# Layer two of a graph network: the last row of every block normalised by VectorE

### What does this kernel compute?

```python
h = jnp.maximum(_layernorm(x, axis=-1), 0.0)
x = x + _L0_gnn_ref(h, edge_index, W_self, b_self, W_neigh, b_neigh)
h = jnp.maximum(_layernorm(x, axis=-1), 0.0)
x = x + _L1_gnn_ref(h, edge_index)

def _L1_gnn_ref(x, edge_index):
    deg = jax.ops.segment_sum(jnp.ones_like(src, dtype=x.dtype), dst, num_segments=n)
    deg_inv_sqrt = jnp.where(deg > 0, deg ** (-0.5), 0.0)
    norm = deg_inv_sqrt[src] * deg_inv_sqrt[dst]
    msgs = x[src] * norm[:, None]
    out = jax.ops.segment_sum(msgs, dst, num_segments=n)
    return jax.nn.relu(out)
```

### Which lines change?

GpSimd's two instructions for the last row of an odd block are gone. VectorE does the same two for the last row of every block, after the block's selection matrix; ScalarE does ten rows in every block. TensorE waits for VectorE's row in every block, and a gather into a slot waits for the row that was read from it.

```diff
--- before.py
+++ after.py
@@ -134,13 +134,9 @@
             return 0
         return 1 if first(place(1, turn, off)[0], 2) else 2 * (off % 2 == 0)
 
-    def by_pool(off):
-
-        return off % 2 == 1
-
-    def pool_rows(turn, off):
-
-        return NB + turn * (RING[1] // 2) + (off + 1) // 2
+    def vector_rows(turn, off):
+
+        return NB + turn * RING[1] + off + 1
 
     def lots(turn, off):
 
@@ -593,30 +589,14 @@
                 if not first(i, RING[l]):
                     pool.wait_ge(h_ready[l], 2 * (i - RING[l]) + 2)
                     pool.sem_inc(idx_seen[l], 1)
-                    if l == 1 and by_pool(off):
-                        pool.wait_ge(row_ready, pool_rows(turn, off) - RING[1] // 2)
+                    if l == 1:
+                        pool.wait_ge(row_ready, vector_rows(turn, off) - RING[1])
                         pool.sem_inc(idx_seen[1], 1)
                     if l == 0:
                         pool.wait_ge(row_ready, i - RING[0] + 1)
                         pool.sem_inc(idx_seen[0], 1)
                 pool.wait_ge(idx_staged[l], turn * (RING[l] // LOT[l]) + off // LOT[l] + 1)
                 pool.sem_inc(idx_seen[l], 1)
-
-            def last_row1(turn, off):
-
-                i, s, _ = place(1, turn, off)
-                r = ROWS1 - 1
-                pool.wait_ge(norm_ready[1], lots(turn, off))
-                pool.sem_inc(idx_seen[1], 1)
-                if not first(i, HR[1]):
-                    pool.wait_ge(agg_ready, i - HR[1] + 1)
-                    pool.sem_inc(idx_seen[1], 1)
-                h = H[1][:, off % HR[1], DRAWS - 1, :]
-                nc.gpsimd.tensor_scalar(h, row(1, s, r), scale[:, s, r:r + 1], shift[:, s, r:r + 1],
-                                        ALU.mult, ALU.add).then_inc(row_scaled, 1)
-                pool.wait_ge(row_scaled, pool_rows(turn, off))
-                pool.sem_inc(idx_seen[1], 1)
-                nc.gpsimd.tensor_scalar(h, h, 0.0, None, ALU.max).then_inc(row_ready, 1)
 
             def last_row(turn, off):
 
@@ -661,8 +641,6 @@
                         pool.wait_ge(s_tab1, 2)
                         pool.sem_inc(idx_seen[1], 1)
                     factors(turn, off + 2, together(turn, off + 2))
-                if l == 1 and there(l, turn, off + 1) and by_pool(off + 1):
-                    last_row1(turn, off + 1)
                 gathers(l, turn, off + GATHER_AHEAD)
 
             def gathers(l, turn, off):
@@ -841,7 +819,7 @@
                 if together(turn, off + 2):
                     roots1(turn, off + 2, together(turn, off + 2))
                 if there(1, turn, off + 1):
-                    normalise(1, turn, off + 1, range(MID1, ROWS1 - by_pool(off + 1)))
+                    normalise(1, turn, off + 1, range(MID1, ROWS1 - 1))
 
             schedule(0, act, step0)
             act.wait_ge(s_disT, 1)
@@ -1006,8 +984,7 @@
                 i, _, _ = place(1, turn, off)
                 this, last = there(1, turn, off), there(1, turn, off - 1)
                 if this:
-                    if by_pool(off):
-                        pe.wait_ge(row_ready, pool_rows(turn, off))
+                    pe.wait_ge(row_ready, vector_rows(turn, off))
                     pe.wait_ge(h_ready[1], 2 * i + 2)
                     pe.wait_ge(sel_ready[1], i + 1)
 
@@ -1421,6 +1398,18 @@
                                 (DL, DL1)[l][:, :, bass.ds(i, 1)].to_broadcast([P, PAIRS, P]),
                                 ALU.is_equal).then_inc(sel_ready[l], 1)
 
+            def last_row1(turn, off):
+                i, s, _ = place(1, turn, off)
+                r = ROWS1 - 1
+                h = H[1][:, off % HR[1], DRAWS - 1, :]
+                dve.wait_ge(norm_ready[1], lots(turn, off))
+                if not first(i, HR[1]):
+                    dve.wait_ge(agg_ready, i - HR[1] + 1)
+                V.tensor_scalar(h, row(1, s, r), scale[:, s, r:r + 1], shift[:, s, r:r + 1], ALU.mult, ALU.add
+                                ).then_inc(row_scaled, 1)
+                dve.wait_ge(row_scaled, vector_rows(turn, off))
+                V.tensor_scalar(h, h, 0.0, None, ALU.max).then_inc(row_ready, 1)
+
             def scales1(turn, off, n):
                 i, s, _ = place(1, turn, off)
                 dve.wait_ge(factored, lots(turn, off))
@@ -1534,6 +1523,7 @@
                     inverses1(turn, off + 2, n)
                 if there(1, turn, off + 1):
                     select(1, turn, off + 1)
+                    last_row1(turn, off + 1)
                 if n:
                     scales1(turn, off + 2, n)
                     shifts1(turn, off + 2, n)
```

### What did one profiled run look like?

One profiled execution on the slowest core, in us unless ns is written; L12 is line 12 of the kernel. 1 busy time (PEld: TensorE's weight loads), 2 busy tenths in 40 slices (PEclk: granted clock), 3 DMA queues, 4 the chain that ended last, 5 costly groups with the idle time before them and its releaser, 6 DMA issues.

```text
span 1350.9 us, 30367 instructions
## 1 busy us (share of the span) xinstructions
PE 858.3 (64%) x9408; PEld 782.7 (58%) x9408; DVE 1039.3 (77%) x2896; ACT 1071.1 (79%) x2774; POOL 885.4 (66%) x1145
## 2 busy tenths in 40 slices
PE   1278888888888888888888890344333344333444
PEld 1278777787777877787887880333333333333343
DVE  7488878877878878888878754677777777777786
ACT  2288888888888888888888873878888778878897
POOL 4667666666666666666666407777777677777772
PEclk6689999999999999999999995565555655556565
DMA  5326565656656565656656425687887878778885
GB/s 186 105 72 191 166 188 163 191 167 169 187 163 190 165 191 164 180 177 177 181 174 193 135 105 187 183 242 229 249 239 231 244 235 232 237 242 229 242 277 199
DMA packets 82230, 259.38 MB, mean 192 GB/s; under 512 B 19986, under 2 KB 20356, under 8 KB 82116
## 3 DMA queue, kind: packets, MB, share of 16 engines
q1 hardware_dynamic: 58948, 210.86, 48.7%
q0 software_dynamic: 22400, 46.91, 14.5%
q10 hardware_dynamic: 768, 0.20, 0.1%
HBM read 152.93 MB, written 104.37 MB: 190 GB/s over the span
## 4 chain that ended last, share of the span: by engine, by line
ACT 36%; another core or an unknown queue 23%; PE 16%; DVE 13%; issue 11%; DMA 1%; DVEq 0%; ACTq 0%
ACT work L788 21%; PE p_O L1025 7%; ACT area L798 5%; DVE ST L1397 5%; ACT area L803 4%; PE p_T L1025 2%; PE p_O L962 2%; ACT p_O L788 2%; DVE area L1490 2%; ACT sd L760 1%; PE p_O L974 1%; PE p_T L912 1%; DVE work L1418 1%; DVE area L1459 1%
## 5 line engine op out<-in xcount | busy, mean ns | idle before, releaser
L788 ACT ACTIVATE work<-X,shift,scale 128x128 f32<-128x128 f32 x1323 | 540.9, 493 | 2.0 <-DVE shift L1434 1.8
L678 POOL DMA_INDIRECT X<-in_x,IDX x392 | 393.4, 1003 | 135.3 <-issue 103.2
L1397 DVE BATCH_NORM_STATS2 ST<-X 128x6 f32<-128x256 f32 x1176 | 406.2, 414 | 2.4 <-issue 0.5
L1025 PE MATMUL p_O<-work 32*128 32x128 f32 x1984 | 203.2, 432 | 310.9 <-remote 261.9
L1025 PEld LDWEIGHTS p_O<-work 32*128 32x128 f32 x1984 | 176.8, 321 | 330.5 <-issue 313.5
L678 POOL DMA_INDIRECT X<-x_table,IDX x294 | 289.1, 983 | 84.2 <-issue 82.7
L788 ACT ACTIVATE p_O<-X,shift,scale 128x128 f32<-128x128 f32 x496 | 201.7, 445 | 84.3 <-DVE area L1490 64.9
L1449 DVE TENSOR_TENSOR p_O<-p_O,rc 128x512 f32<-128x512 f32 x196 | 136.2, 695 | 134.8 <-remote 98.8
L962 PE MATMUL p_O<-wnT,area 128*128 128x128 f32 x1568 | 217.2, 282 | 0.0
L974 PEld LDWEIGHTS p_O<-wsT,area 128*128 128x128 f32 x1568 | 206.7, 192 | 7.8 <-issue 0.3
L974 PE MATMUL p_O<-wsT,area 128*128 128x128 f32 x1568 | 207.4, 275 | 0.0
(11 more groups left out here) (177 smaller groups left out, 1209.3 us busy)
## 6 DMA issues: line engine op xcount, KB each, us to landing
x_table<-area SPq DMA_DIRECT2D x98, 528.0 KB
X<-x_table SPq DMA_DIRECT2D x98, 528.0 KB
X<-in_x SPq DMA_DIRECT2D x98, 512.0 KB
out_x<-area SPq DMA_DIRECT2D x98, 512.0 KB
X<-in_x,IDX POOLq DMA_INDIRECT x392
X<-x_table,IDX POOLq DMA_INDIRECT x294
moved<-held SPq DMA_DIRECT2D x32, 12.2 KB
es<-in_src SPq DMA_DIRECT2D x1, 488.5 KB, 3.5
```

The source lines that it names most:

```text
L678: nc.gpsimd.indirect_dma_start(got(s)[:, k, 0:w], None, table, bass.IndirectOffsetOnAxis(ap=IDX[:, s, k:k + 1], axis=0)).then_inc(gathered ...
L788: last = nc.scalar.activation(o, row(l, s, r), ACT.Relu, bias=shift[:, s, r:r + 1], scale=scale[:, s, r:r + 1])
L1025: ends[half] = nc.tensor.matmul(outs1[p][g][:, c], SEL[1][q, p, part_of, :], H[1][q, p, draw, :], start=False, stop=(half == 1 and part_of ...
L1397: last = V.bn_stats(ST[:, s, r:r + 2, :].rearrange("p r k -> p (r k)"), pair.rearrange("p r c -> p c r"))
```

### What were the times without the change?

| what | value |
|---|---|
| time, median of 3 | 1353.98 us (1350.3 to 1354.61) |
| the profiled execution, its time | 1352.74 us |
| its span | 1350.9 us |
| PE, PEld busy | 858.3 us (64%), 782.7 us (58%) |
| DVE busy | 1039.3 us (77%) |
| ACT busy | 1071.1 us (79%) |
| POOL busy | 885.4 us (66%) |
| from 1000 to 1250 us, inside layer two: PE, DVE, ACT, POOL busy | 95.22, 191.60, 199.06, 179.89 us |
| the same stretch: granted clock of PE, DMA share | 0.55, 0.80 |

### Did it help?

The edit cost 3.5% of the run time.

The kernel became slower: 1401.16 us (median of 9 runs, 1396.05 to 1407.52) against 1354.29 us beside it (10 runs), a ratio of 1.0352, interval 1.0323 to 1.0381, or 47 us.

What follows compares the result with a forecast made beforehand. It took layer two's loop of ScalarE, TensorE and VectorE as the bound: 1.0 us added minus 0.4 saved a pair, 29 us over 48 pairs, a third counted, about 9 us, giving 1363 us, range 1316 to 1383.

Steps and rivals of the forecast that it cites:

- GpSimd is not what VectorE or ScalarE is seen to wait for, so I count nothing for it.: Layer two: GpSimd's removed multiply-add (453 ns) and maximum (927 ns), half as often as blocks, were credited with no time saved.
- The cost of VectorE's two passes: Layer two, between selection and second addition: two passes of about 0.25 us over 128 columns, some 0.5 us a block.
- the share of a third: Of the worst-case 29 us over 48 pairs, a third, about 9 us, was taken to show, part hiding in VectorE's waits.
- The loop of ScalarE, TensorE and VectorE: Layer two: ScalarE, TensorE, VectorE, ScalarE closes on itself, VectorE's last additions in it; a pair of blocks takes 10.65 us.
- The strongest way to the other side: TensorE's odd products, waiting for GpSimd's row, set the pair's length; without it 1.1 us less, about 1302 us; faster 0.35.
- VectorE's work could set the pace: Layer two, in the faster case: without GpSimd a pair falls by 1.1 us to VectorE's own work, about 1302 us.

### Why was the prediction wrong?

It forecast slightly slower, 1363 us within 1316 to 1383, and 1401.16 us was measured. The direction held by luck: it was forecast for VectorE's added work, and with GpSimd's pause given back, VectorE's work still in place, the changed kernel took 1356.97 us beside 1355.28 us of the kernel before. The size and the reason were wrong.

- **The step that failed: "GpSimd is not what VectorE or ScalarE is seen to wait for, so I count nothing for it."** The main cause of the 47 us is that GpSimd, with this row, lost the break that the row made in its gathers. With GpSimd's row taken out of the kernel before, and nothing added to any engine, the time rose from 1355.0 to 1402.08 us. With a pause in the same place given back to GpSimd in the changed kernel, by the old two waits and two maxima over a tile that nobody reads, it fell to 1356.97 us; with the two waits alone it was 1365.33. TensorE gives signals, semaphore increments, with the last products of a step, and VectorE and TensorE's next step wait for them. While gathers followed one another they came late, up to 7.5 us after the product in the kernel before and up to 14.1 us in the changed one, and mostly in the breaks (31 of 32 late signals after the change, from 880 to 1280 us). The row made a break after every six gathers, once in two blocks; without it they come in trains of nine and three, and 20 of 98 signals come over 8 us late, nearly one in every four blocks, where before none of the 62 did that the trace holds.
- **The cost of VectorE's two passes** was put at 0.5 us a block, at worst 29 us net over layer two, of which a third would show. The passes took 0.57 us a block; the two rows that the estimate came from, 182 ns for 22 columns and 670 ns for 512, give 0.29 us a pass on a straight line, not 0.25, so 0.58. Added to the kernel before, ScalarE keeping its row, they cost 7 us, about an eighth of their 55 us in 98 blocks. That is near the 9 us counted, but the share of a third was a guess that no run bears out. It was a side matter.
- **The loop of ScalarE, TensorE and VectorE** was read as what sets a pair's length. It closes only through TensorE's signal, and that signal was late in the kernel before as well, by 6.7 us in every second block. With the gathers replaced by plain transfers of as many bytes the lateness vanished (0.48 us at the median) and the kernel before took 1273.5 us. The page before put 261.9 us of TensorE's idle time ahead of these products down to "remote", which the prediction passed over.
- **The strongest way to the other side**, that TensorE's odd products wait for GpSimd's row and a pair falls by 1.1 us without it, had the right engine and the wrong sign, and its 1.1 us is worked out from no row. In the kernel before a row was done at 1103.15 us, and the products that read it started at 1112.12.
- **That VectorE's work could set the pace** shows only where the signals are prompt: with plain transfers the changed kernel took 1306.55 us and the kernel before 1273.5 us, 33 us less, with VectorE busy 97% of a stretch of 250 us in the changed one.

### What carries over to other kernels?

Before work is moved off GpSimd, look at what its pauses let through: here 1.4 us of work and a wait in every two blocks kept the trains of gathers short, and taking them away cost 47 us. A wait that the profile puts down to "remote" on one core is worth following to its semaphore: compare the time of the signal with the issue of the instruction that gives it. Where the two lie microseconds apart, find what runs between them, and take that away in an experiment.

### What did the runs show of the hardware?

While GpSimd issued gathers back to back, about 1.26 us from one to the next (a train, which ends where over 1.9 us lie between two starts), the signals of TensorE's products (tiles of 32 rows by 128 columns, f32) mostly did not come, though the products were issued: of the late ones between 880 and 1280 us, 38 of 39 fell into a break between trains before the change and 31 of 32 after it. With only the two waits given back it was 32 of 46, so there are exceptions. ScalarE's signals were not late there: within the train from 1103.32 to 1109.72 us of the kernel before its square roots ended at 1106.11, and VectorE, which waits for them, started at 1106.14.

```profile
1105.80 0.31 ACT L766 ACTIVATE sd<-ST,eps 128x22 f32<-128x22 f32 x1
...
1106.14 0.29 DVE L1409 RECIPROCAL rstd<-sd 128x22 f32<-128x22 f32 x1 [0.20 <-ACT sd L766]
```

In the kernel before a late signal of TensorE came 2.3 us after the start of a train's last gather (median of 39 between 880 and 1280 us). With as many bytes moved by plain transfers, at 289 GB/s against 237 GB/s before in the same stretch, TensorE's signals came 0.48 us after the last product (median); so it is not the load on memory alone. The Trainium skill states that a software-issued transfer's span ends when its descriptors are written, not when its data has moved (Perfetto Trace Analysis, "DMA Instruction — SWDGE (GPSIMD)"). The trace agrees: in the kernel before a gather's span is 0.95 us at the median, and the queue's packets, counted in the order of the gathers, show its data start to move 3.35 us after the span's start.

This bears on what holds the signals. At 35 of the 39 late signals of the kernel before the last two gathers of the train had not begun to move their data. So TensorE's signal does not wait until the train's data have landed.

What is held, the products or only their signals, and whether by the writing of a gather's descriptors or by transfers still under way, stays open: no run separates them. Layer one, with four gathers a block, shows the signal of a block's sums 2.6 us after its last product at the median, in both kernels; that it hangs on the gathers there too was not tried.
